# Table work of a fused convolution and FFN kernel placed in three batches, and three moves at the end

## The chip, the cores and the metric

One core of a Trainium2 chip runs the whole program once. The metric is the device time of one launch in microseconds, lower is better. The kernel before takes 198.91 us, the median of three runs (198.63 to 201.58).

## The reference, cut to what matters

The input `x` is (128 rows, 32 heads, 512 positions). Each head has its own causal filter of 512 taps; the rows are masked to a length, filtered, masked again, and go through a linear layer with a small mixture of low-rank experts. The result is added to `x`.

```python
# conditioning: one long filter per head, from 64 complex modes
K = 2.0 * jnp.einsum('hn,hnl->hl', Cs, jnp.exp(dtA[:, :, None] * jnp.arange(512))).real
u_m = u * mask[:, None, :]
y = causal_convolution(u_m, K) + u_m * D[:, None]        # written with rfft/irfft
y = y * mask[:, None, :]
# feed-forward on y, four active experts of rank 8
base = jnp.einsum('bth,oh->bto', y, W_base) + b_base
z = jnp.einsum('bth,erh->bter', y, A)
alpha = softmax(log(prior + 1e-12) + y @ router_W.T + router_b)
out = x + base + sum over experts of alpha * 2 * (z @ B)
```

The filter `K` of a head is separable: its index is `16 * coarse + fine`, so a table of 32 coarse factors and a table of 16 fine factors per mode give all 512 taps by one small matrix product over the modes. That is the "table work" of this document.

## The kernel before, in words

**Layout.** Per head `h` the 512 x 512 Toeplitz matrix `T` of the filter is loaded from a padded copy of the filter in DRAM (`kpad`), as a 128 x 512 tile `t_raw`. Each operand of TensorE is split in two parts that add up to fp32 accuracy: `t_hi` and `u_hi`, `c_hi` (ScalarE, ACT, makes them by a copy with rounding) and `t_lo`, `u_lo` (GpSimd, POOL, by a subtraction; VectorE, DVE, for the first heads) and `c_lo` (DVE). A product takes three matmuls: hi hi, hi lo, lo hi.

**Step.** All five queues go through steps `s`. In step `s` TensorE (PE) runs `convolve(s)` (L903), `ffn(s-1)` bank 1 (second half of the outputs, expert activations and router logits, L921), `turn_z(s-2)` (a transpose of the 98 gated expert activations, L936), three of four blocks of `ffn(s-1)` bank 0, `experts(s-2)` (L943), and the last block. DVE in step `s`: `residual(s-3)` (adds `x`, L750), logits and maximum of head `s-2`, the gating chain to `z_rows`, the mask on the convolution of head `s` (L802), and `c_lo(s)` (L823). ACT in step `s`: the splits of `u` and `t` of head `s+1`, the exponential and the two copies to `z_rows` of head `s-2`, `z_t` of head `s-2` (L515), `c_hi(s)`. POOL: `u_lo` and `t_lo` of head `s+1`. The SP queue issues every DMA, two heads ahead, and stores the output of head `s-3`.

**Joined convolution.** From head `FAR0` on, two of the twelve convolution matmuls (128 columns each) are replaced by one of 256 columns into `far_ps`, and DVE adds its two halves to the result (L777 to L800). Before, `FAR0` is 6.

**Order.** The order in each queue is written out by hand; semaphores with counts are the only ties. Steps 0 to 5 and 30 on are straight-line code, 6 to 29 a loop (`LOOP`, L219, in pairs of steps).

**Table work.** The heads are made in batches: `BATCHES` is heads 0 to 7 and 8 to 31. For a batch the tables need decays (POOL, `decays`, L394, five doublings), the angles of the fine table (DVE, four operations, L597 to L606) and of the coarse table (ACT, one activation per head, or POOL, L373; then DVE, L591 and L594), two sines (ACT, `fine_sines` and `coarse_sines`, L446 and L451), a rotation, a join and two products (DVE, L688 to L697), the products on PE (`k_products`, L849, two matmuls per head in the trace), an addition of `D` on DVE, and stores to `kpad` by SP. The first batch is made before step 0 and bounds the first load of `T`; the second is spread over steps 0 to 5 and must be in `kpad` before the load of `T` of head 8.

**Warm-up.** While PE waits for the first `T` it runs matmuls on a zero tile (`warm_up`, L861).

Of the kernel before, what the change touches and what calls it, by code (L numbers as in the profile page):

```python
# [19 lines left out]
BATCHES = ((0, 8), (8, H))  # L20
MIDDLE = 19
# [6 lines left out]
WARM_UP, FILL, EARLY = 8, 2, 10  # L28
FAR0 = 6
# [35 lines left out]
def s4d_lora_ffn(nc, u_in, x_in, modes_in, d_in, len_in, act_in, wt_in, bias_in, la_in, lb_in, rw_in,  # L65
# [6 lines left out]
    with ExitStack() as ctx:  # L72
# [6 lines left out]
        def sem(name):  # L79
# [95 lines left out]
        late_k_ps = pick_ps[:, 0:(G - 2) * FINE].rearrange("p (g b) -> p g b", b=FINE)  # L175
# [12 lines left out]
        k_stored = [sem(f"k_stored{n}") for n in range(3)]  # L188
        coarse_ready, late_coarse_ready = sem("coarse_ready"), sem("late_coarse_ready")
        first_block_loaded, first_block_hi, first_block_lo = (  # L190
            sem("first_block_loaded"), sem("first_block_hi"), sem("first_block_lo"))
# [27 lines left out]
        LOOP = (3, 15)  # L219
# [15 lines left out]
        def _(sp):  # L235
# [29 lines left out]
            row = kpad[0:1, :]  # L265
# [5 lines left out]
            def store_late_k():  # L271
                sp.wait_ge(k_ready, 3)
                for h in range(GH):
                    rows = kpad[2 * GH + h::GH, P:].rearrange("g (a b) -> a g b", b=FINE)
                    sp.dma_start(rows, k_sb[h * COARSE:(h + 1) * COARSE, 2:, :]).then_inc(k_stored[2], 16)
# [3 lines left out]
            sp.dma_start(t_raw[:, 0, 0:P], bass.AP(row.tensor, row.offset + 1, [[1, P], [1, P]])).then_inc(  # L279
                first_block_loaded, 16)  # L280
            sp.dma_start(t_raw[:, 0, P:], bass.AP(row.tensor, row.offset + 1 + P, [[1, P], [1, L - P]])).then_inc(
                t_loaded[0], 16)
            load_t(1, 1)

            def step(s, p, inner):
                if here(s + 2, inner):
                    sp.wait_ge(u_lo_ready, s + 1)
                    load_u(s + 2, p)
                    sp.wait_ge(t_lo_ready, s + 1)
                    if inner or s == 2:  # L290
                        sp.wait_ge(k_stored[1], 16)
                    if inner:
                        sp.wait_ge(k_stored[2], 16 * GH)
                    load_t(s + 2, p)
# [3 lines left out]
                if not inner and s == 5:  # L298
                    store_late_k()
# [20 lines left out]
        def _(pool):  # L320
# [50 lines left out]
            def coarse_turns(hs, done):  # L371
                count = hs.stop - hs.start
                P_.tensor_tensor(ang_c[:, hs], turn[:, 1, hs].rearrange("p (h o) -> p h o", o=1).broadcast_to([P, count, COARSE]),  # L373
                                 coarse.rearrange("p (o n) -> p o n", o=1).broadcast_to([P, count, COARSE]),
                                 ALU.mult).then_inc(pool_step, 1)
                pool.wait_ge(pool_step, done + 1)
                return P_.tensor_scalar(ang_c[:, hs], ang_c[:, hs], const[:, C_OFF:C_OFF + 1], 1.0, ALU.add, ALU.mult)
# [16 lines left out]
            def decays(first, last, done, widths=(1, 2, 4, 8, 16)):  # L394
                for w in widths:
# [3 lines left out]
                    if first and w == 16:  # L399
                        pool.wait_ge(first_block_lo, 1)  # L400
# [13 lines left out]
            pool.wait_ge(t_lo_ready, 1)  # L414
            coarse_turns(slice(MIDDLE, H), done).then_inc(late_coarse_ready, 1)
            done += 1
            pool.wait_ge(t_lo_ready, 2)

            def split(h, p, inner):
                split_u(h, p)  # L420
                split_t(h, p)

# [4 lines left out]
        def _(act):  # L427
# [49 lines left out]
            act.wait_ge(first_block_loaded, 16)  # L477
            A.activation(t_hi[:, 0, 0:P], t_raw[:, 0, 0:P], ACT.Copy).then_inc(first_block_hi, 1)
            act.wait_ge(t_loaded[0], 16)
            A.activation(t_hi[:, 0, P:], t_raw[:, 0, P:], ACT.Copy).then_inc(t_hi_ready, 1)  # L480
            split_t(1, 1, 16)

            def step(s, p, inner):
# [9 lines left out]
                if (inner or 2 <= h < H) and not behind:  # L493
                    split(h)
# [13 lines left out]
                if behind:  # L508
                    split(s + 1)

# [22 lines left out]
        def _(dve):  # L533
# [165 lines left out]
            late = slice(*BATCHES[1])  # L699

            def late_k_out():
                dve.wait_ge(k_done, 3)
                V.tensor_tensor(k_sb[:, 2:], late_k_ps, d_lag0[:, 2:], ALU.add).then_inc(k_ready, 1)
# [8 lines left out]
            t_f = did(fine_join(hs))  # L712
            after(t_f)
            fine_side(hs).then_inc(table_ready, 1)
            dve.wait_ge(len_loaded, 16)
# [3 lines left out]
            dve.wait_ge(d_loaded, 16)  # L719
            for g in range(2):  # L720
                dve.wait_ge(k_done, g + 1)
                V.tensor_tensor(k_sb[:, g], first_k_ps[g], d_lag0[:, g], ALU.add).then_inc(k_ready, 1)
# [5 lines left out]
            for j in range(J):  # L728
                dve.wait_ge(w_hi_ready, j + 1)
                V.tensor_tensor(w_lo[:, j, 0:L], w_raw[:, j], w_hi[:, j, 0:L].bitcast(f32), ALU.subtract).then_inc(w_ready, 1)  # L730
            dve.wait_ge(w_hi_ready, J + 1)
            V.tensor_tensor(w_lo[:, :, L:], pick_a_ps, w_hi[:, :, L:].bitcast(f32), ALU.subtract).then_inc(w_ready, 1)
            dve.wait_ge(first_block_hi, 1)
            V.tensor_tensor(t_lo[:, 0, 0:P], t_raw[:, 0, 0:P], t_hi[:, 0, 0:P].bitcast(f32), ALU.subtract).then_inc(first_block_lo, 1)
# [5 lines left out]
            dve.wait_ge(t_hi_ready, 1)  # L740
            V.tensor_tensor(t_lo[:, 0, P:], t_raw[:, 0, P:], t_hi[:, 0, P:].bitcast(f32), ALU.subtract).then_inc(t_lo_ready, 1)
            after(t_f)
            fine_rest(late).then_inc(ang_ready, 1)

# [3 lines left out]
            def step(s, p, inner):  # L748
                q = 1 - p
                def residual(h):  # L750
# [16 lines left out]
                if here(s - 3, inner) and not last:  # L767
                    residual(s - 3)
                h = s - 2
                if here(h, inner):  # L770
# [3 lines left out]
                    V.tensor_reduce(neg_max[:, p], logit[:, p], AX.X, ALU.max, negate=True).then_inc(max_ready, 1)  # L774
                    if joined:
# [14 lines left out]
                if last:  # L790
                    residual(s - 3)
                if not inner and s == 2:
                    b_rows = slice(LORA_K - 2, LORA_K)
                    V.scalar_tensor_tensor(lora_b[b_rows, :], lora_b[b_rows, :].bitcast(f32), const[b_rows, C_LAST:C_LAST + 1],
                                           b_raw[b_rows, :], ALU.mult, ALU.add).then_inc(lora_b_ready, 1)
                if here(s, inner):
# [10 lines left out]
                    if not inner and s == 1:  # L807
                        after(table_step[0])
                        coarse_rest(late).then_inc(ang_ready, 1)
                    if not inner and s == 2:  # L810
                        dve.wait_ge(sin_ready, 3)
                        table_step[0] = did(fine_rotate(late))
                    if not inner and s == 3:
# [3 lines left out]
                    if not inner and s == 4:  # L817
                        dve.wait_ge(sin_ready, 4)
                        coarse_side(late).then_inc(table_ready, 1)
                    if not inner and s == 5:  # L820
                        late_k_out()
                    dve.wait_ge(c_hi_ready, s + 1)
                    V.tensor_tensor(c_lo[:, p], conv_ps[:, p], c_hi[:, p].bitcast(f32), ALU.subtract).then_inc(c_lo_ready, 1)  # L823
                if not inner and s == 0:
                    dve.wait_ge(coarse_ready, MIDDLE)
# [213 lines left out]
```

## Time and profile before

| | |
|---|---|
| median of three runs | 198.91 us (198.63 to 201.58) |
| profiled execution | 198.56 us |
| its span, first to last instruction | 196.8 us |
| PE busy | 183.9 us (93% of the span) |
| DVE, ACT, POOL busy | 140.9, 98.4, 94.0 us |
| granted TensorE clock | 1.0 over the span |

The span is what the rows count, from 0 at the first instruction. The profiled execution is 1.76 us longer than its span. A row of the timeline gives start, duration, engine, line, operation, written tile and read tiles, shapes, and in brackets how long the engine sat idle before it and what it waited for. The ends of matmuls are modelled, and consecutive ones overlap, so the start-to-start distance is the cost of one. A row marked PEld is a weight load, which runs beside the matmuls.

### The profile page before, as it was taken

What the parts mean: (1) busy time and instruction counts of PE and PEld (TensorE: products, weight loads), DVE (VectorE), ACT (ScalarE), POOL (GpSimd) and SP (SyncE); (2) the same over time, 40 slices, a digit from 0 to 9 for tenths busy, and PEclk for the clock granted to TensorE, in tenths of its full rate; (3) what the DMA queues carried; (4) which work ended last, traced back from release to release, by engine and by line L of the source; (5) the groups of instructions that cost most, each with busy time, mean ns of one, the idle gap of its engine ahead of it and who ended that gap; (6) DMA issues with size and microseconds to landing.
All of it is one profiled execution on the core that took longest, in us unless ns stands there. A gap on an engine that the chain in (4) does not pass through costs nothing.

```text
span 196.8 us, 4605 instructions
## 1 busy us (share of the span) xinstructions
PE 183.9 (93%) x1336; PEld 174.1 (88%) x1336; DVE 140.9 (72%) x417; ACT 98.4 (50%) x293; POOL 94.0 (48%) x97
## 2 busy tenths in 40 slices
PE   0499899899999999999999999999999999999992
PEld 0368789799999999999999999999999999999981
DVE  4999997877566766667777666676666666667753
ACT  2779467455436544444445555445545544444330
POOL 5549474955244544555555555444444444555000
PEclk9999999999999999999999999999999999999999
DMA  3810484484288767675666566666666665643332
GB/s 112 308 82 14 151 263 114 127 258 153 68 270 281 242 193 218 179 219 170 219 189 199 187 213 205 194 190 202 213 213 213 207 208 184 217 145 107 108 110 107
DMA packets 21093, 35.68 MB, mean 181 GB/s; under 512 B 3498, under 2 KB 4554, under 8 KB 20956
## 3 DMA queue, kind: packets, MB, share of 16 engines
q1 hardware_dynamic: 21084, 35.57, 57.9%
q8 instruction: 4, 0.07, 0.1%
q14 instruction: 5, 0.04, 0.1%
HBM read 27.09 MB, written 8.47 MB: 181 GB/s over the span
## 4 chain that ended last, share of the span: by engine, by line
PE 76%; DVE 17%; ACT 2%; issue 2%; DMA 1%; DVEq 0%
PE ffn_ps L931 45%; PE conv_ps L917 23%; PE ffn_ps L950 4%; DVE w_lo L730 2%; PE zt_ps L941 2%; PE pick_ps L912 2%; DVE conv_ps L802 1%; DVE ang_c L594 1%; DMA modes<-modes_in 1%; DVE o_sb L762 1%; DVE ex_q L564 1%; ACT L498 1%; DVE sin_f L691 1%; DVE sin_f L688 1%; ACT c_hi L523 1%
## 5 line engine op out<-in xcount | busy, mean ns | idle before, releaser
L931 PE MATMUL ffn_ps<-w_hi,c_hi 128*128 128x256 f32 (+1 forms) x256 | 78.4, 306 | 0.7 <-DVE o_sb L762 0.7
L387 POOL TENSOR_TENSOR u_split<-u_raw,u_split 128x512 fp32r<-128x512 f32 x31 | 41.0, 1322 | 75.2 <-ACT u_split L440 75.2
L931 PE MATMUL ffn_ps<-w_hi,c_lo 128*128 128x256 f32 (+1 forms) x256 | 74.0, 289 | 0.0
L931 PE MATMUL ffn_ps<-w_lo,c_hi 128*128 128x256 f32 (+1 forms) x256 | 73.8, 288 | 0.0
L931 PEld LDWEIGHTS ffn_ps<-w_hi,c_hi 128*128 128x128 f32 x256 | 48.1, 188 | 1.2 <-issue 1.0
L931 PEld LDWEIGHTS ffn_ps<-w_lo,c_hi 128*128 128x128 f32 x256 | 48.4, 189 | 0.0
L931 PEld LDWEIGHTS ffn_ps<-w_hi,c_lo 128*128 128x128 f32 x256 | 48.2, 188 | 0.0
L823 DVE TENSOR_TENSOR c_lo<-conv_ps,c_hi 128x512 fp32r<-128x512 f32 x32 | 22.1, 691 | 29.4 <-ACT c_hi L523 29.4
L391 POOL TENSOR_TENSOR t_lo<-t_raw,t_hi 128x512 fp32r<-128x512 f32 x30 | 40.0, 1335 | 0.6 <-ACT t_hi L444 0.6
L917 PE MATMUL conv_ps<-u_split,t_hi 128*128 128x512 f32 (+2 forms) x196 | 38.9, 335 | 0.0
L917 PEld LDWEIGHTS conv_ps<-u_split,t_hi 128*128 128x128 f32 x196 | 31.8, 189 | 2.8
L515 ACT ACTIVATE z_t<-zt_ps 98x128 fp32r<-98x128 f32 x32 | 8.9, 277 | 41.2 <-PE zt_ps L941 41.2
L917 PE MATMUL conv_ps<-u_split,t_lo 128*128 128x512 f32 (+1 forms) x124 | 23.6, 312 | 0.6 <-POOL t_lo L391 0.3
L802 DVE TENSOR_TENSOR conv_ps<-conv_ps,mask 128x512 f32<-128x512 f32 x32 | 22.4, 699 | 1.3 <-PE conv_ps L917 0.3
L917 PEld LDWEIGHTS conv_ps<-u_split,t_lo 128*128 128x128 f32 x124 | 20.8, 188 | 2.4 <-POOL t_lo L391 0.5
L762 DVE TENSOR_TENSOR o_sb<-ffn_ps,x_sb 128x512 f32<-128x512 f32 x31 | 21.4, 689 | 0.1
L444 ACT ACTIVATE t_hi<-t_raw 128x512 fp32r<-128x512 f32 x31 | 19.5, 629 | 2.3 <-DMA t_raw<-kpad 2.3
L498 ACT ACTIVATE expd<-logit,neg_max 128x4 f32<-128x4 f32 x32 | 9.5, 297 | 22.2 <-DVE neg_max L774 22.1
L523 ACT ACTIVATE c_hi<-conv_ps 128x512 fp32r<-128x512 f32 x32 | 18.9, 592 | 3.2 <-DVE conv_ps L802 3.0
L440 ACT ACTIVATE u_split<-u_raw 128x512 fp32r<-128x512 f32 x32 | 20.0, 628 | 0.0
L505 ACT ACTIVATE z_rows<-az 128x32 fp32r<-128x32 f32 x32 | 7.4, 230 | 18.5 <-DVE az L783 18.5
L789 DVE TENSOR_TENSOR z_rows<-az,z_rows 128x32 f32<-128x32 f32 x32 | 8.1, 252 | 11.4 <-ACT z_rows L505 11.4
(140 smaller groups left out, 205.9 us busy)
## 6 DMA issues: line engine op xcount, KB each, us to landing
u_raw<-u_in SPq DMA_DIRECT2D x32, 256.0 KB, 3.4
x_sb<-x_in SPq DMA_DIRECT2D x32, 256.0 KB, 3.0
t_raw<-kpad SPq DMA_DIRECT2D x31, 256.0 KB, 3.7
out<-o_sb SPq DMA_DIRECT2D x31, 256.0 KB, 2.1
w_raw<-wt_in SPq DMA_DIRECT2D x1, 1024.0 KB, 5.5
lb<-lb_in SPq DMA_DIRECT2D x1, 256.0 KB
la<-la_in SPq DMA_DIRECT2D x1, 256.0 KB
out<-o_sb SPq DMA_DIRECT2D x2, 128.0 KB, 1.8
```

The lines of the kernel that those rows point to most:

```text
L387: P_.tensor_tensor(u_lo[:, p], u_raw[:, p], u_hi[:, p].bitcast(f32), ALU.subtract).then_inc(u_lo_ready, 1)
L391: P_.tensor_tensor(t_lo[:, p], t_raw[:, p], t_hi[:, p].bitcast(f32), ALU.subtract).then_inc(t_lo_ready, 1)
L440: A.activation(u_hi[:, p], u_raw[:, p], ACT.Copy).then_inc(u_hi_ready, 1)
L444: A.activation(t_hi[:, p], t_raw[:, p], ACT.Copy).then_inc(t_hi_ready, 1)
L498: nc.scalar.activation(expd[:, p], logit[:, p], ACT.Exp, bias=neg_max[:, p], accum_out=exp_sum[:, p]).then_inc(exp_ready, 1)
L515: nc.scalar.activation(z_t[0:LORA_K, p], zt_ps[0:LORA_K, 0:P], ACT.Copy).then_inc(zt_ready, 1)
L523: nc.scalar.activation(c_hi[:, p], conv_ps[:, p], ACT.Copy).then_inc(c_hi_ready, 1)
L762: V.tensor_tensor(o_sb[:, q].rearrange("p (a n) -> p a n", a=2), ffn_ps[:, q, :, 0:HALF], x_sb[:, q].rearrange("p (a n) -> p a n", a=2), A ...
L802: V.tensor_tensor(conv_ps[:, p], conv_ps[:, p], mask[:, :, :].rearrange("p j b -> p (j b)"), ALU.mult).then_inc(c_ready, 1)
L823: V.tensor_tensor(c_lo[:, p], conv_ps[:, p], c_hi[:, p].bitcast(f32), ALU.subtract).then_inc(c_lo_ready, 1)
L917: mm = nc.tensor.matmul(conv_ps[:, p, d * P:], t[:, p, d * P:(d + 1) * P], u[:, p, 0:L - d * P], start=(n == 0 and d == 0), stop=(n == 2 a ...
L931: mm = nc.tensor.matmul(ffn_ps[:, p, bank, 0:cols.stop - cols.start], cc[:, p, j * P:(j + 1) * P], w[:, j, cols], start=(n == 0 and j == 0 ...
```

## The change: what it does

The heads are made in three batches, 0 to 7, 8 to 15 and 16 to 31, the last spread over steps 4 to 12; eight more steps are straight-line code; the first batch is made in two halves of four heads; the first `T` is one DMA, not two; `FAR0` is 3; the late products have their own place in PSUM; the warm-up matmuls are distributed anew. At the end `residual(29)` stands ahead of `c_lo(31)` on DVE, and `turn_z(31)` ahead of the last three ffn matmuls on PE.

```diff
-BATCHES = ((0, 8), (8, H))
-MIDDLE = 19
+BATCHES = ((0, 8), (8, 16), (16, H))
-WARM_UP, FILL, EARLY = 8, 2, 10
-FAR0 = 6
+WARM_UP, EARLY = 2, 9
+FAR0 = 3
-        late_k_ps = pick_ps[:, 0:(G - 2) * FINE]...
+        late_k_ps = zt_ps[:, P:P + (G - 2) * FINE]...
-        LOOP = (3, 15)
+        LOOP = (7, 15)
 SP
-            sp.dma_start(t_raw[:, 0, 0:P], ...).then_inc(first_block_loaded, 16)
-            sp.dma_start(t_raw[:, 0, P:], ...).then_inc(t_loaded[0], 16)
+            load_t(0, 0)
+                    if not inner and s == 6:
+                        sp.wait_ge(k_stored[2], 16 * GH)
                     if inner:
-                        sp.wait_ge(k_stored[2], 16 * GH)
+                        sp.wait_ge(k_stored[3], 16 * GH)
-                if not inner and s == 5:
-                    store_late_k()
+                if not inner and s == 4:
+                    store_late_k(1)
+                if not inner and s == 12:
+                    store_late_k(2)
 POOL
             def split(h, p, inner):
                 split_u(h, p)
                 split_t(h, p)
+                if not inner and h == 4:
+                    coarse_turns(slice(*BATCHES[2])).then_inc(pool_step, 1)
+                if not inner and h == 5:
+                    coarse_offset(slice(*BATCHES[2])).then_inc(late_coarse_ready, 1)
+                if not inner and h == 6:
+                    pool_done[0] = decays(*BATCHES[2], pool_done[0], (1, 2, 4))
+                if not inner and h == 7:
+                    pool_done[0] = decays(*BATCHES[2], pool_done[0], (8,))
+                if not inner and h == 8:
+                    pool_done[0] = decays(*BATCHES[2], pool_done[0], (16,))
 ACT, before step 0
-            coarse_angles(BATCHES[1][0], MIDDLE - 4)
+            coarse_angles(8, 15)
+            act.wait_ge(t_loaded[0], 16)
+            A.activation(t_hi[:, 0, 0:P], ...).then_inc(first_block_hi, 1)
+            A.activation(t_hi[:, 0, P:], ...).then_inc(t_hi_ready, 1)
             act.wait_ge(picked, 3)
             A.activation(w_hi[:, :, L:], pick_a_ps, ACT.Copy).then_inc(w_hi_ready, 1)
-            coarse_angles(MIDDLE - 4, MIDDLE)
-            ... (the two activations of t_hi of head 0)
             split_t(1, 1, 16)
+            coarse_angles(15, 16)
+            fine_sines(1)
 ACT, in the steps
+                if not inner and s == 1:
+                    act.wait_ge(conv_done, 1)
+                    split_u(2, q, 32)
                 (exponential and z_rows of head s-2)
+                if not inner and s == 8:
+                    fine_sines(2)
                 (z_t of head s-2, c_hi of head s)
-                if not inner and s == 0:
-                    fine_sines(1)
                 if not inner and s == 1:
+                    split_t(2, q, 32)
                     coarse_sines(1)
+                if not inner and s == 8:
+                    coarse_sines(2)
 DVE, before step 0
-            t_f = did(fine_rotate(hs))
-            coarse_side(hs).then_inc(table_ready, 1)
-            ... (join and fine_side of eight heads, mask, then k_sb of both groups)
+            front, back = slice(0, GH), slice(GH, 2 * GH)
+            ... (rotate, coarse_side, join, fine_side of front)
+            ... (rotate, coarse_side, join of back)
+            dve.wait_ge(k_done, 1)
+            V.tensor_tensor(k_sb[:, 0], first_k_ps[0], d_lag0[:, 0], ALU.add).then_inc(k_ready, 1)
+            fine_side(back).then_inc(table_ready, 1)
             ... (mask)
+            dve.wait_ge(k_done, 2)
+            V.tensor_tensor(k_sb[:, 1], ...)
             ... (u_lo of head 0, w_lo of four blocks)
+            ... (t_lo of head 0: first block, then the rest)
             ... (w_lo of the expert columns, then the four fine operations of `late`)
 DVE, in the steps
+                    s == 1: coarse_whole(late), coarse_rest(late)   after the mask
+                    s == 2: both lora_b parts after neg_max(0); fine_rotate(late), fine_join(late) after the mask
+                    s == 3: fine_side(late), coarse_side(late)
+                    s == 4: late_k_out(1) after neg_max; fine_turns(third)
+                    s == 5: fine_offset(third), fine_whole(third)
+                    s == 6: fine_rest(third)
+                    s == 7: coarse_whole(third), coarse_rest(third)
+                    s == 9: fine_rotate(third)
+                    s == 10: fine_join(third), fine_side(third)
+                    s == 11: coarse_side(third)
+                    s == 12: late_k_out(2) after neg_max
+                    if not inner and s == H - 1:
+                        residual(H - 3, p)
                     dve.wait_ge(c_hi_ready, s + 1)
                     V.tensor_tensor(c_lo[:, p], ...)
 PE
             for g in range(2):
+                pe.wait_ge(table_ready, 2 * g + 2)
                 k_products(...)
+                if g == 0:
+                    warm_up(1)
             ... (three warm-ups after three of the four picks, before two after each)
             def turn_z(h, p, inner):
+                if not inner and h == 2:
+                    pe.wait_ge(k_ready, 3)
+                if not inner and h == 10:
+                    pe.wait_ge(k_ready, 4)
 PE, step H
                     experts(s - 2, p, inner)
-                    ffn(s - 1, q, 0, range(2, J), inner)
+                    ffn(s - 1, q, 0, range(2, 3), inner)
+                    turn_z(s - 1, q, inner)
+                    ffn(s - 1, q, 0, range(3, J), inner)
 PE, after the steps
-                if s == 4:
-                    pe.wait_ge(table_ready, 4)
-                    k_products(late_k_ps, 2, G)
+                if s == 3:
+                    pe.wait_ge(table_ready, 6)
+                    k_products(late_k_ps[:, 0:2], 2, 4)
+                if s == 11:
+                    pe.wait_ge(table_ready, 8)
+                    k_products(late_k_ps[:, 2:], 4, G)
```

`late` is now heads 8 to 15 and `third` heads 16 to 31. The lines of DVE in the steps are shortened to what is called in which step; each operation that reads the one before it waits for it.

## Rows read from the trace of the kernel before

**Rows 1.** Page, part 1: busy time, share of the span, instructions.
```profile
PE 183.9 (93%) x1336; PEld 174.1 (88%) x1336; DVE 140.9 (72%) x417; ACT 98.4 (50%) x293; POOL 94.0 (48%) x97
```
**Rows 2.** Stretch of step 29: busy time (instructions) of each engine, clock, DMA.
```profile
172.59:177.80 5.21, 5.21 (x41) 5.06 (x39) 3.61 (x13) 2.54 (x9) 2.53 (x3) 1.00 0.38 121
```
**Rows 3.** Timeline of PE, first ffn to convolution of head 6.
```profile
26.65 0.37 PE L931 MATMUL ffn_ps<-w_hi,c_hi 128*128 128x292 f32 x1
...
35.07 1.41 PE L917 MATMUL conv_ps<-u_split,t_hi 128*128 128x512 f32 x8
...
37.92 0.38 PE L931 MATMUL ffn_ps<-w_hi,c_hi 128*128 128x292 f32 x1 [0.27 <-DVE o_sb L762]
...
41.49 1.38 PE L917 MATMUL conv_ps<-u_split,t_hi 128*128 128x512 f32 x8
...
46.87 0.60 PE L853 MATMUL pick_ps<-amp 128*32 128x16 f32 x48
...
52.82 0.28 PE L912 MATMUL pick_ps<-u_split,t_hi 128*128 128x256 f32 x1
```
**Rows 4.** Timeline of DVE, SP and ACT up to the first mask.
```profile
9.56 0.42 DVE L606 TENSOR_TENSOR ang_f<-ang_f,sin_f 128x256 f32<-128x256 f32 x1
...
14.08 0.29 DVE L694 TENSOR_TENSOR amp<-amp,sin_f 128x128 f32<-128x128 f32 x1
...
15.23 0.26 DVE L722 TENSOR_TENSOR k_sb<-ffn_ps,d_lag 128x16 f32<-128x16 f32 x2 [0.26 <-issue]
...
17.57 0.34 SPq L279 DMA_DIRECT2D t_raw<-kpad  x1
...
21.12 0.55 DVE L597 TENSOR_TENSOR ang_f<-turn,const 128x384 f32<-128x384 f32 x1
...
21.41 0.53 ACT L480 ACTIVATE t_hi<-t_raw 128x384 fp32r<-128x384 f32 x1 [0.62 <-DMA t_raw<-kpad]
...
23.09 0.55 DVE L741 TENSOR_TENSOR t_lo<-t_raw,t_hi 128x384 fp32r<-128x384 f32 x1
...
24.45 0.70 DVE L802 TENSOR_TENSOR conv_ps<-conv_ps,mask 128x512 f32<-128x512 f32 x1
```
**Rows 5.** Timeline of DVE and ACT, late table work in steps 1 and 2.
```profile
27.49 1.80 DVE L594 TENSOR_TENSOR ang_c<-ang_c,sin_c 128x768 f32<-128x768 f32 x1
...
29.32 0.85 ACT L454 ACTIVATE sin_c<-ang_c 128x768 f32<-128x768 f32 x1 [0.38 <-DVE ang_c L594]
30.19 1.28 ACT L498 ACT_TABLE_LOAD   x1
...
31.48 0.30 ACT L498 ACTIVATE expd<-logit,neg_max 128x4 f32<-128x4 f32 x1
```
**Rows 6.** Timeline of ACT, DVE and PE, steps 29 and 30.
```profile
176.34 0.28 ACT L515 ACTIVATE z_t<-zt_ps 98x128 fp32r<-98x128 f32 x1 [1.43 <-PE zt_ps L941]
...
177.13 0.69 DVE L823 TENSOR_TENSOR c_lo<-conv_ps,c_hi 128x512 fp32r<-128x512 f32 x1 [1.09 <-ACT c_hi L523]
...
177.20 0.40 PE L950 MATMUL ffn_ps<-lora_b,z_t 98*128 98x256 f32 x2
...
178.72 0.30 ACT L498 ACTIVATE expd<-logit,neg_max 128x4 f32<-128x4 f32 x1 [0.58 <-DVE neg_max L774]
...
179.89 0.40 DVE L789 TENSOR_TENSOR z_rows<-az,z_rows 128x32 f32<-128x32 f32 x1 [0.30 <-ACT z_rows L505]
...
181.24 0.27 PE L941 MATMUL zt_ps<-const,z_rows 128*98 128x128 f32 x1
```
**Rows 7.** Timeline of DVE and PE, the end.
```profile
187.51 0.68 DVE L762 TENSOR_TENSOR o_sb<-ffn_ps,x_sb 128x512 f32<-128x512 f32 x1
...
188.33 0.37 PE L931 MATMUL ffn_ps<-w_hi,c_hi 128*128 128x292 f32 x1 [0.42 <-DVE o_sb L762]
...
192.50 0.27 PE L941 MATMUL zt_ps<-const,z_rows 128*98 128x128 f32 x1
193.13 0.50 PE L950 MATMUL ffn_ps<-lora_b,z_t 98*128 98x256 f32 x2 [0.37 <-ACT z_t L515]
```

More of the change, by code:

```diff
@@ L492, in step @@
                 behind = not inner and s == 2
-                if (inner or 2 <= h < H) and not behind:
+                if not inner and s == 1:
+                    act.wait_ge(conv_done, 1)
+                    split_u(2, q, 32)
+                elif (inner or 2 <= h < H) and not behind:
                     split(h)
@@ L718, in _ @@
                             ALU.is_gt).then_inc(mask_ready, 1)
[L719 to L722, printed above, removed]
+            dve.wait_ge(k_done, 2)
+            V.tensor_tensor(k_sb[:, 1], first_k_ps[1], d_lag0[:, 1], ALU.add).then_inc(k_ready, 1)
             dve.wait_ge(u_hi_ready, 1)
@@ L749, in step, with residual @@
                 q = 1 - p
-                def residual(h):
+                def residual(h, q):
                     dve.wait_ge(lora_done, h + 1)
@@ L766, in step @@
                 joined = inner or FAR0 <= s < H
-                if here(s - 3, inner) and not last:
-                    residual(s - 3)
+                if here(s - 3, inner) and not last and (inner or s != H):
+                    residual(s - 3, q)
                 h = s - 2
@@ L790, in step @@
                 if last:
[L791 to L795, printed above, removed]
+                    residual(s - 3, q)
                 if here(s, inner):
@@ L812, in step @@
                         table_step[0] = did(fine_rotate(late))
+                        after(table_step[0])
+                        table_step[0] = did(fine_join(late))
                     if not inner and s == 3:
@@ new lines, in step @@
+                    if not inner and s == 6:
+                        after(table_step[0])
+                        fine_rest(third).then_inc(ang_ready, 1)
+                    if not inner and s == 7:
+                        dve.wait_ge(late_coarse_ready, 1)
+                        table_step[0] = did(coarse_whole(third))
+                        after(table_step[0])
+                        coarse_rest(third).then_inc(ang_ready, 1)
+                    if not inner and s == 9:
+                        dve.wait_ge(sin_ready, 5)
+                        table_step[0] = did(fine_rotate(third))
@@ new lines, in step @@
+                    if not inner and s == 10:
+                        after(table_step[0])
+                        table_step[0] = did(fine_join(third))
+                        after(table_step[0])
+                        dve.wait_ge(amp_c_ready, 3)
+                        fine_side(third).then_inc(table_ready, 1)
+                    if not inner and s == 11:
+                        dve.wait_ge(sin_ready, 6)
+                        coarse_side(third).then_inc(table_ready, 1)
+                    if not inner and s == H - 1:
+                        residual(H - 3, p)
@@ L833, in step @@
-                if not inner and s == 2:
-                    after(table_step[0])
-                    table_step[0] = did(fine_join(late))
-            table_step = [0]
             steps(dve, step, 0, H + 3)
@@ L970, in step @@
                     experts(s - 2, p, inner)
-                    ffn(s - 1, q, 0, range(2, J), inner)
+                    ffn(s - 1, q, 0, range(2, 3), inner)
+                    turn_z(s - 1, q, inner)
+                    ffn(s - 1, q, 0, range(3, J), inner)
+                    return
+                if not inner and s == H + 1:
+                    experts(s - 2, p, inner)
                     return
```

116 lines of the change are left out of this document (63 added, 53 removed).

## The prediction

> **What bounds the kernel now.** I read the page's busy times first [rows 1]: PE is busy 93% of the span, the others far less. Then one step of the loop by itself [rows 2]: 5.21 us, PE busy for all of them, DVE 3.61, ACT 2.54, POOL 2.53. So from the loop on PE alone sets the pace, and work that the change moves there costs nothing as long as it fits into idle time and delays no operation that PE waits for. What can be won lies where PE is not full: before its first ffn at 26.65, in step 3, and at the end. Then the timeline of PE [rows 3]. From the first ffn to conv(3), at 35.07, take 8.42. Step 3 runs to 41.49, which is 6.42, 1.21 over a loop step; inside it ffn(2) at 37.92 waits for residual(0) on DVE. Step 4 takes 5.38 up to the late products at 46.87, and from there to the first joined convolution, at 52.82, 5.95: the products cost 5.95 - 5.38 = 0.57. The cause of the long step 3 is in [rows 5]: the batch of 24 heads makes one DVE subtraction last 1.80, the sine waits for it, the table load of the exponential waits for the sine, and exp(0) starts only at 31.48; all that follows in steps 2 and 3 is late.
>
> **Step 1, up to the first ffn: -1.15.** Four table operations on eight heads end at 14.08 + 0.29 = 14.37 [rows 4]; on four heads I take two thirds of their time, some 0.4 less. k_sb of the first group, at 15.23, then stands behind three short operations instead of the mask, so at about 14.7, and the load of T goes out at 17.05 instead of 17.57. One DMA instead of two: the second piece was there at 21.41, 3.84 after the first issue; I take 3.55 for the whole, so T at 20.6 and both parts of t_hi by 21.4 instead of 21.94. The larger part is on DVE: t_lo's rest started at 23.09, behind table operations of 24 heads; now it stands ahead of them, at 21.4. Between it and the mask remain w_lo's columns (0.25) and the four fine operations of eight heads. For 24 heads these took the stretch 21.12 to 24.45 without t_lo, some 2.8; a third is 0.95; the last of them on eight heads took 0.42 in the first batch; I take 1.2. So mask(0) starts at 23.35 instead of 24.45, and from there to the ffn the same chain of mask, t_lo(1) and c_lo(0) takes 2.15 instead of 2.20: first ffn at 25.5. Bounds: 0.5 (T no earlier and table operations slowed by POOL) to 1.6 (T at 20.3, table operations at 0.95). The waits put earlier, for `d_in` and `len_in` on DVE, are for loads issued at the very start; on ACT fine_sines(1) now stands ahead of c_hi(0), but its angles are there before the mask ends. The warm-ups are fewer, with about half a microsecond of idle PE before conv(0); the granted clock before is 1.0 over the whole span, its idle stretches included, so I price that at nothing.
>
> **Step 2, steps 2 to 5: -1.8.** With eight heads the 1.80 subtraction shrinks to about 0.5, the row of that width [rows 4], coarse_sines(1) ends near 27.9, the load near 29.2, and exp(0) is 2.3 earlier, more than the 1.15 by which PE is. Both lora_b parts lie in the wait for it. Then t_lo(3) is there at about 33.9 and residual(0) at 34.6, and conv(3) and ffn(2) need them at 35.1 and 35.7. So step 3 falls to a loop step: -1.21. Next to be late would be t_lo(2) on POOL, with some 0.4 to spare. Bounds: 0.4 of the stall stays, or none. Joining from head 3 makes steps 3 to 5 loop steps of 5.21; step 4 and the rest of step 5 took 11.33 with the products, and now take 10.42 and 0.3 for 16 products: -0.6. The added far operations of DVE are already in the 3.61 of a loop step [rows 2]. conv(6) so starts at 25.5 + 8.42 + 15.63 + 0.3 = 49.85 instead of 52.82: **2.97 earlier**, steps 1 and 2 together.
>
> **Step 3, the third batch: +0.5 on PE, the rest hidden but for ACT.** 32 products after step 11: two thirds of 0.57 and a second change of work, 0.5 (0.4 to 0.9). DVE's pieces in steps 4 to 11 stand between the mask and c_lo, where it waits 1.09 for c_hi [rows 6]. The largest, step 7, is 512 wide twice, about 1.1; at the rate of the 1.80 row it is 1.6, half a microsecond over, and z_rows of the next head (179.89) has 1.1 until PE's transpose (181.24): nothing. POOL idles 2.68 a step [rows 2], two of its splits; no piece is more. SP issues four stores in step 4 and four in step 12 instead of once; at 0.34 each [rows 4] that is 1.4 ahead of loads issued two steps before use: nothing. PE's added waits (table_ready 6 and 8 after steps 3 and 11, k_ready ahead of turn_z(2) and turn_z(10)) hold everything behind them on PE, but each is met 2 us or more earlier. Eight steps more of straight-line code: steps 4 and 5 were such before and show no gap; nothing, 0.4 at most.
>
> **Step 4, two table switches on ACT: +0.8.** fine_sines(2) in step 8 stands between exponentials, so ACT loads the sine table there and the exponential's again ahead of exp(7). In the trace a load takes 1.28, starts 0.02 after the sine ends and is followed at once by the exponential [rows 5]. Laid into the steady step [rows 6]: after the z_rows copies ACT idles 1.43 before z_t(6); a load and a sine of 512 columns (0.63; the 0.85 of 768 columns would scale to 0.57) make it 0.5 late, which experts (at 177.20, with z_t done at 176.62) just cover. c_hi(8) and c_lo(8) are 0.5 late, covered by c_lo's lead. But then come coarse_sines(2) (0.6), the two splits of head 10, and a load, all ahead of exp(7): at about 180.55 instead of 178.72, 1.83 late. z_rows then end that much later than 180.1, and PE's transpose at 181.24 had only some 1.0 in hand: PE waits **0.8**, once. Queued behind the waiting exp on DVE are z_lo(7), the mask of head 9 and c_lo(9); they are 1.8 late, and after PE's own 0.8 the rest lies in the lead of ffn(9). Bounds: nothing (if ACT catches up) to 3.4 (below).
>
> The Trainium skill, "ScalarE: Activation LUTs", section "What ACT_TABLE_LOAD costs", gives a switch 1283 ns of load and 1380 ns of drain, 2.66 us in all, which speaks against a pair of sines between exponentials. The row agrees with the load and shows no drain behind it; by the page's figure the sum below would come out at an estimated +0.7 instead of -2.05. I go by the row.
>
> **Step 5, the end: -0.4.** ffn(31) at 188.33 needs both c_lo(31) and residual(29), the latter at 187.51 to 188.19 [rows 7]. In the other order the same two operations stand one behind the other, and end at the same time unless residual(29) can start before c_hi(31) is done: 0 to 0.1. turn_z(31), at 192.50, moves up by three matmuls, and ACT copies z_t while PE does these three: experts(31), which waited 0.37 at 193.13, finds z_t ready or nearly so: -0.35.
>
> **Sum.** -2.97 + 0.5 + 0.8 - 0.4 = -2.05. The profiled execution took 198.56, its span and 1.76 around it; so 196.5. It lies 0.35 below the median of the runs, and I take 196.7.
>
> **The rivals.**
> - *The switch costs PE nothing*, 17%: ACT is idle for 2.67 of a step [rows 2] and the chain to turn_z has 1.0 in hand. Against it: five operations stand in one queue ahead of exp(7). Then 0.8 less, 195.9.
> - *The start gains little*, 20%: the first T hangs on a store and a load in sequence, whose latencies the change doesn't shorten; POOL and DVE slow each other (the 1.80 row). With 0.5 for step 1 and 0.4 of the stall left, 197.8. For it: the row at 21.41 waits for a DMA. Against: t_lo at 23.09 was late for DVE's sake.
> - *Slower than before: a switch in mid-stream costs ACT twice its load*, 2.57, since the engine empties, 8%. Its place is step 8: z_t(6) is 1.8 late, experts(6) wait 1.2, exp(7) then waits for 1.3 more twice over, and PE loses 3.4 instead of 0.8: 0.55 above before, 199.3. It decides from about 2.3 per switch, where the other 2.85 are used up. Against it: exp at 31.48 follows the load by 0.01. The page named above would have it so.
>
> **How the numbers follow.** Forecast 47%, the rivals 17, 20 and 8, some 8% for what I don't see. The three likeliest cases lie at 195.9, 196.7 and 197.8, each uncertain by some 0.7 (step 1 by 0.5, the stall by 0.4, products and switches); 195.0 to 198.9 holds 8 in 10. About 2%, 4 us, can be told from no change here: faster by more takes 194.9 or less, the hidden switch with every bound on the good side, 9%; slower by more, 202.9, takes several bounds at once, 4%; within it 87%.
>
> **What would show it.** The first ffn at 25.5 (step 1); conv(3) to conv(4) in 5.2 and the products (step 2); two more table loads of 1.28 in steps 8 and 9, and a wait of PE for z_rows of 0.8 in step 9 at turn_z(7) (step 4); no wait of experts(31) for z_t, or 0.1 at most (step 5). It is wrong if conv(6) starts after 51, if PE idles in steps 4 to 7 or 10 to 30, or if step 9 costs over 1.5.

## The result, and the profile after

The changed kernel takes **196.44 us** (median of four runs, 196.28 to 196.52) against 198.99 for the kernel before in the same job (median of four, 198.63 to 201.58). The ratio on record is 0.9884 (95% interval 0.9862 to 0.9905); it is formed of fast runs and not of these medians, since an unchanged kernel is at times slower at a lower clock, as the kernel before was in three of eleven later runs (200.7 at a mean clock of 0.982, the others 198.3 to 198.6 at 0.997 to 1.0). The change is within 2%, and the time lies inside the predicted range, 0.3 below the predicted 196.7. The profiled execution took 196.39, its span is 194.6 (before 196.8), and the granted TensorE clock is 1.0 over the span.

Part 1 of the page answers to [rows 1]: busy us, share of the span, instructions.

```profile
PE 181.9 (93%) x1326; PEld 172.0 (88%) x1326; DVE 144.0 (74%) x441; ACT 100.4 (52%) x294; POOL 92.6 (48%) x102
```

PE is still the bound; DVE and ACT have a little more to do, POOL a little less. Where the 2.2 of span went is read from PE's timeline, which answers to [rows 3]. Columns: start, duration, engine, line, operation. L966 is the first matmul of a joined convolution, so the distance of two such rows is one step.

```profile
25.41 0.37 PE L985 MATMUL ffn_ps<-w_hi,c_hi 128*128 128x292 f32 x1
...
33.82 0.28 PE L966 MATMUL pick_ps<-u_split,t_hi 128*128 128x256 f32 x1
...
37.42 0.29 PE L999 MATMUL zt_ps<-const,z_rows 128*98 128x128 f32 x1
...
39.30 0.32 PE L905 MATMUL zt_ps<-amp 128*32 128x16 f32 x16
39.55 0.38 PE L966 MATMUL pick_ps<-u_split,t_hi 128*128 128x256 f32 x1
...
50.06 0.28 PE L966 MATMUL pick_ps<-u_split,t_hi 128*128 128x256 f32 x1
```

The first ffn starts at 25.41 instead of 26.65, conv(6) at 50.06 instead of 52.82. Step 3 lasts 5.73: a loop step of 5.21, about 0.3 for 16 products, and 0.2 too much, most of it a wait ahead of turn_z(1) (the transpose at 37.42). From conv(4) on every step lasts 5.19 to 5.31 but two: step 9 with 5.67 and step 11, with the 32 products, with 5.64.

Start-up on DVE, SP and ACT, answering to [rows 4]:

```profile
14.36 0.17 DVE L741 TENSOR_TENSOR k_sb<-ffn_ps,d_lag 128x16 f32<-128x16 f32 x1
...
16.71 0.81 SPq L252 DMA_DIRECT2D t_raw<-kpad  x2
...
20.43 0.31 ACT L485 ACTIVATE t_hi<-t_raw 128x128 fp32r<-128x128 f32 x1 [1.31 <-DMA t_raw<-kpad]
...
21.19 0.56 DVE L760 TENSOR_TENSOR t_lo<-t_raw,t_hi 128x384 fp32r<-128x384 f32 x1
...
23.22 0.69 DVE L837 TENSOR_TENSOR conv_ps<-conv_ps,mask 128x512 f32<-128x512 f32 x1
```

k_sb of the first group is 0.87 earlier than in [rows 4], the load of T 0.86, the mask 1.23.

Step 9, timelines of ACT and PE (the bracket is the idle time before the instruction and what ended it):

```profile
62.66 1.28 ACT L459 ACT_TABLE_LOAD   x1
63.95 0.63 ACT L459 ACTIVATE sin_f<-ang_f 128x512 f32<-128x512 f32 x1
...
66.81 1.28 ACT L511 ACT_TABLE_LOAD   x1
68.11 0.30 ACT L511 ACTIVATE expd<-logit,neg_max 128x4 f32<-128x4 f32 x1
...
69.57 0.29 PE L999 MATMUL zt_ps<-const,z_rows 128*98 128x128 f32 x1 [0.30 <-ACT z_rows L519]
```

The forecast pair of loads is there, each followed at once by its function, and so is the wait at turn_z(7). Step 9 is 0.46 longer than a loop step.

Steps 2 and 3 on POOL and DVE, the stretch that the forecast did not foresee:

```profile
30.92 1.30 POOL L386 TENSOR_TENSOR u_split<-u_raw,u_split 128x512 fp32r<-128x512 f32 x1 [2.25 <-ACT u_split L450]
32.17 1.48 POOL L390 TENSOR_TENSOR t_lo<-t_raw,t_hi 128x512 fp32r<-128x512 f32 x1
33.72 1.30 POOL L386 TENSOR_TENSOR u_split<-u_raw,u_split 128x512 fp32r<-128x512 f32 x1
...
36.22 1.05 POOL L372 TENSOR_TENSOR ang_c<-turn,const 128x512 f32<-128x512 f32 x1
...
31.20 1.30 DVE L704 TENSOR_TENSOR sin_f<-sin_f,coef 128x256 f32<-128x256 f32 x1
32.54 1.27 DVE L707 TENSOR_TENSOR sin_f<-sin_f 128x128 f32<-128x128 f32 x1
33.72 0.68 DVE L888 TENSOR_TENSOR c_lo<-conv_ps,c_hi 128x512 fp32r<-128x512 f32 x1
...
36.47 0.85 DVE L828 TENSOR_TENSOR z_rows<-az,z_rows 128x32 f32<-128x32 f32 x1 [0.30 <-ACT z_rows L518]
```

Two small table operations of 256 and 128 elements (rotation and join) last 1.30 and 1.27, and c_lo(2) and z_rows(1) are late behind them. z_rows(1) then takes 0.85 for 32 elements and ends 0.05 after the POOL row at 36.22, the first coarse angles of the third batch; turn_z(1) waits for it.

The end, DVE and PE, answering to [rows 7]:

```profile
185.13 0.69 DVE L789 TENSOR_TENSOR o_sb<-ffn_ps,x_sb 128x512 f32<-128x512 f32 x1 [0.60 <-PE ffn_ps L1008]
185.74 0.68 DVE L888 TENSOR_TENSOR c_lo<-conv_ps,c_hi 128x512 fp32r<-128x512 f32 x1
...
186.53 0.37 PE L985 MATMUL ffn_ps<-w_hi,c_hi 128*128 128x292 f32 x1 [0.32 <-issue]
...
190.33 0.27 PE L999 MATMUL zt_ps<-const,z_rows 128*98 128x128 f32 x1
...
190.97 0.50 PE L1008 MATMUL ffn_ps<-lora_b,z_t 98*128 98x256 f32 x2
```

From ffn(31) to experts(31) it is 4.44 instead of 4.80.

### The profile page after: what moved, and what is told of

Same layout as the page of the kernel before. It is cut to its first block, busy times and chain, and to the rows that moved or that the text cites. A ratio compares the mean times of both kernels' runs of the same rounds, so it can differ in the third digit from the quotient of the medians.

```text
span 194.6 us, 4403 instructions
## 1 busy us (share of the span) xinstructions
PE 181.9 (93%) x1326; PEld 172.0 (88%) x1326; DVE 144.0 (74%) x441; ACT 100.4 (52%) x294; POOL 92.6 (48%) x102
## 4 chain that ended last, share of the span: by engine, by line
PE 80%; DVE 9%; DMA 4%; ACT 3%; issue 2%; DVEq 0%; ACTq 0%; SPq 0%
PE ffn_ps L985 48%; PE conv_ps L971 24%; PE ffn_ps L1008 4%; PE zt_ps L999 2%; PE pick_ps L966 2%; DMA t_raw<-kpad 2%; DMA kpad<-k_sb 1%; DMA modes<-modes_in 1%; DVE ex_q L580 1%; ACT L459 1%; ACT c_hi L538 1%; DVE conv_ps L837 0%; DVE o_sb L789 0%; PE zt_ps L905 0%; DVE t_lo L841 0%
## 5 line engine op out<-in xcount | busy, mean ns | idle before, releaser
L386 POOL TENSOR_TENSOR u_split<-u_raw,u_split 128x512 fp32r<-128x512 f32 x31 | 40.5, 1306 | 74.8 <-ACT u_split L450 74.7
L390 POOL TENSOR_TENSOR t_lo<-t_raw,t_hi 128x512 fp32r<-128x512 f32 x30 | 38.9, 1295 | 0.9 <-ACT t_hi L454 0.9
L971 PE MATMUL conv_ps<-u_split,t_hi 128*128 128x256 f32 (+3 forms) x190 | 38.2, 337 | 0.0
L971 PEld LDWEIGHTS conv_ps<-u_split,t_hi 128*128 128x128 f32 x190 | 31.0, 189 | 2.8
L828 DVE TENSOR_TENSOR z_rows<-az,z_rows 128x32 f32<-128x32 f32 x32 | 9.7, 302 | 10.7 <-ACT z_rows L518 10.7
```

What stands on the lines that cost most here:

```text
L386: P_.tensor_tensor(u_lo[:, p], u_raw[:, p], u_hi[:, p].bitcast(f32), ALU.subtract).then_inc(u_lo_ready, 1)
L390: P_.tensor_tensor(t_lo[:, p], t_raw[:, p], t_hi[:, p].bitcast(f32), ALU.subtract).then_inc(t_lo_ready, 1)
L828: V.tensor_tensor(z_rows[:, p, E * R:2 * E * R], az[:, p], z_rows[:, p, 0:E * R], ALU.subtract).then_inc(z_lo_ready, 1)
L971: mm = nc.tensor.matmul(conv_ps[:, p, d * P:], t[:, p, d * P:(d + 1) * P], u[:, p, 0:L - d * P], start=(n == 0 and d == 0), stop=(n == 2 a ...
```

## The experiments

All but the sixth are variants of the changed kernel; the sixth starts from the kernel before. Experiments 1 to 10 were executed once each, and single times scatter by a few tenths, so their verdicts rest on the traces.

**1. No table switch.** The sines of the third batch become plain copies (the tables of heads 16 to 31 are then not computed).

```diff
-A.activation(sin_f[:, :, hs], ang_f[:, :, hs], ACT.Sin, ...)   # sin_c likewise
+A.activation(sin_f[:, :, hs], ang_f[:, :, hs], ACT.Sin if n < 2 else ACT.Copy, ...)
```

> The changed kernel with the two sines of heads 16 to 31 replaced by copies of the same size, so no table is switched in steps 8 and 9 (the filter values of these heads are not computed). Theory, the switch: exp(7) starts near 66.6 instead of 68.11, turn_z(7) doesn't wait, and step 9 (conv(9) to conv(10)) falls from 5.67 to 5.21; span 194.1 instead of 194.6. Rival, the width of the sines or DVE's pieces set step 9: it stays above 5.5.

195.85, span 194.1; step 9 lasts 5.23. ACT and PE in steps 8 and 9:

```profile
64.11 0.28 ACT L530 ACTIVATE z_t<-zt_ps 98x128 fp32r<-98x128 f32 x1 [1.05 <-PE zt_ps L999]
...
66.49 0.30 ACT L511 ACTIVATE expd<-logit,neg_max 128x4 f32<-128x4 f32 x1
...
69.02 0.27 PE L999 MATMUL zt_ps<-const,z_rows 128*98 128x128 f32 x1
```

With the two sine-shaped activations but no load, 1.05 of ACT's idle time ahead of z_t(6) remains and exp(7) starts 0.92 into its step, as in the loop step of [rows 6]. So the activations cost nothing here, and two loads less the remaining idle time, 2 x 1.28 - 1.05 = 1.51, is how late exp(7) is in the changed kernel (2.43 into the step, 68.11 after a start of 65.68). The switch costs PE 0.44 to 0.46.

**2. exp(7) ahead of the splits.** In step 9 ACT makes exp(7) first, then the split of u of head 10, the two copies of z, and the split of T.

```diff
-                elif (inner or 2 <= h < H) and not behind:
+                elif (inner or 2 <= h < H) and not behind and (inner or s != 9):
                     split(h)
                 ... (exponential)
+                    if not inner and s == 9:
+                        act.wait_ge(conv_done, s)
+                        split_u(s + 1, q, 8 * (s + 1 - q) + 16)
                 ... (two copies to z_rows)
+                if not inner and s == 9:
+                    split_t(s + 1, q, 8 * (s + 1 - q) + 16)
```

> The switches stay, but in step 9 the splits of head 10 on ACT go behind exp(7) and behind the z_rows copies. Theory, the queue ahead of exp(7) is the price and a switch is 1.28 without a drain: exp(7) at about 67.1, 0.5 late, which the lead of turn_z(7) covers; step 9 5.21, span 194.1. Rival 1, the splits are late in turn: conv(10) or its t_lo part waits 0.3 or more in step 10. Rival 2, a switch costs 2.6 or more in all: exp(7) at 68 or later, step 9 above 5.6.

196.25; step 9 still lasts 5.62: missed. exp(7) is early enough (66.96), yet the transpose is not. POOL, DVE and PE:

```profile
67.95 1.30 POOL L386 TENSOR_TENSOR u_split<-u_raw,u_split 128x512 fp32r<-128x512 f32 x1 [5.15 <-ACT u_split L450]
...
68.14 1.17 DVE L833 TENSOR_TENSOR z_rows<-az,z_rows 128x32 f32<-128x32 f32 x1 [0.30 <-ACT z_rows L521]
...
69.40 0.29 PE L1004 MATMUL zt_ps<-const,z_rows 128*98 128x128 f32 x1 [0.23 <-issue]
```

The edit moved POOL's subtraction to just ahead of DVE's z_rows(7), which in the changed kernel takes 0.19 (at 69.28) and here 1.17, ending 0.06 after POOL's operation. The same thing as in step 2.

**3. Half the width.** Rotation and join of step 2 on four of their eight heads (the other four are left unrotated).

```diff
-table_step[0] = did(fine_rotate(late))     # fine_join likewise
+table_step[0] = did(fine_rotate(slice(8, 12)))
```

> Rotation and join of the second batch in step 2 on four of its eight heads only (the other four stay unrotated). In the changed kernel they last 1.30 and 1.27, for 256 and 128 elements. Theory, an operation of DVE on two SBUF operands is held until POOL's running operation ends: still 1.1 to 1.3 each, c_lo(2) near 33.7, step 3 (conv(3) to conv(4)) 5.7. Rival, each element is slower while POOL runs: 0.65 each, c_lo(2) near 33.15, step 3 near 5.55.

196.54; step 3 lasts 5.74, as before the edit. DVE at half the width:

```profile
31.31 1.18 DVE L704 TENSOR_TENSOR sin_f<-sin_f,coef 128x128 f32<-128x128 f32 x1
32.53 1.20 DVE L707 TENSOR_TENSOR sin_f<-sin_f 128x64 f32<-128x64 f32 x1
```

Half the elements save about 0.1 each. What sets the duration is POOL: its operations end at 32.35 and 33.64, DVE's at 32.49 and 33.73. The rival, a slower rate per element, is refuted.

**4. The join one step later.**

```diff
     s == 2:  table_step[0] = did(fine_rotate(late))
-             after(table_step[0])
-             table_step[0] = did(fine_join(late))
     s == 3:  after(table_step[0])
+             table_step[0] = did(fine_join(late))
+             after(table_step[0])
```

> The join of the second batch moves from step 2 to step 3 on DVE, where POOL is idle. Theory: c_lo(2) near 33.15 instead of 33.72, z_lo(1) half a microsecond earlier, turn_z(1) no longer waits, step 3 5.55 instead of 5.73, span 194.4. Rival: the tables come later and PE waits for them ahead of the products after step 3, so step 3 stays at 5.7 or grows.

196.22; step 3 lasts 5.52, turn_z(1) starts at 37.25 without a wait. DVE:

```profile
35.92 0.41 DVE L828 TENSOR_TENSOR z_rows<-az,z_rows 128x32 f32<-128x32 f32 x1 [0.30 <-ACT z_rows L518]
...
37.18 0.28 DVE L707 TENSOR_TENSOR sin_f<-sin_f 128x128 f32<-128x128 f32 x1
```

In its new place, where POOL does nothing from 37.29 on, the same join takes 0.28 instead of 1.27. The rotation stays where it was and still lasts 1.31. So moving the held join alone gives back the 0.21 of step 3: z_rows(1) comes at 35.92 instead of 36.47, ahead of POOL's coarse angles (36.24 to 37.29 in this run), and takes 0.41. Moving that POOL operation instead was not tried.

**5. DVE's old order with the small batch.** t_lo's rest behind three of the four fine operations, the expert columns of w_lo ahead of t_lo's first block.

```diff
-            (t_lo first block; t_lo rest; w_lo expert columns; four fine operations)
+            (w_lo expert columns; t_lo first block; three fine operations; t_lo rest; the fourth)
```

> The changed kernel with DVE's old order ahead of step 0: the columns of w_lo, the first block of t_lo, three fine operations, then the rest of t_lo. Theory, DVE's order matters, by the width of these operations for eight heads: mask(0) near 23.65 instead of 23.22, first ffn near 25.85 instead of 25.41. Rival, the arrival of T or the sum of DVE's work sets it: first ffn within 0.1 of 25.41.

197.27; the first ffn starts at 26.33, 0.92 later than in the changed kernel, twice what I expected. DVE and PE:

```profile
21.55 0.31 DVE L758 TENSOR_TENSOR w_lo<-ffn_ps,w_hi 128x144 fp32r<-128x144 f32 x1 [1.75 <-ACT w_hi L488]
...
22.11 0.50 PE L939 MATMUL conv_ps<-u_split,t_lo 128*128 128x512 f32 x1 [0.34 <-DVE t_lo L760]
```

I had counted t_lo's rest alone. But ACT now makes the expert columns of w_hi behind t_hi, so a w_lo that stands ahead of t_lo's first block holds DVE until 21.55, and the first matmul with t_lo starts at 22.11 instead of 21.42: 0.69, of which 0.18 is T's later arrival in this run.

**6. The kernel before with the new order alone.**

```diff
-            (w_lo expert columns; t_lo first block; ... ; t_lo rest)
+            (t_lo first block; t_lo rest; w_lo expert columns; ...)
```

> The kernel before with the new order alone: t_lo of head 0 ahead of the columns of w_lo and the fine operations of 24 heads. Theory, the order pays only with the small batch, since DVE now waits for t_hi (21.94) and still has 2.8 of table operations ahead of mask(0): mask(0) near 25.3 instead of 24.45, first ffn near 27.4 instead of 26.65. Rival, the order is what was won: first ffn near 25.5.

200.10 against 198.42 for the kernel before; the first ffn starts at 28.14 (before 26.65), 1.49 later where I had expected 0.75. DVE and PE:

```profile
22.51 1.24 DVE L597 TENSOR_TENSOR ang_f<-turn,const 128x384 f32<-128x384 f32 x1
...
25.95 0.69 DVE L802 TENSOR_TENSOR conv_ps<-conv_ps,mask 128x512 f32<-128x512 f32 x1
...
27.29 0.87 PE L917 MATMUL conv_ps<-u_split,t_lo 128*128 128x512 f32 x4 [2.64 <-DVE t_lo L806]
```

t_lo's rest ends 1.3 earlier than in [rows 4], but the table work of 24 heads, 3.4 with an operation of 1.24 (0.55 in [rows 4]; here POOL works beside it from 22.45 to 23.34), now stands whole between it and the mask. So the order pays with the small batch (experiment 5) and costs with the large one.

**7. The first batch in one piece.** Eight heads at once, the mask ahead of k_sb.

```diff
-            (front: rotate, coarse, join, fine; back: rotate, coarse, join; k_sb[0]; back: fine; mask; k_sb[1])
+            (all: rotate, coarse, join, fine; mask; k_sb[0]; k_sb[1])
```

> The changed kernel with the tables of the first batch on eight heads at once and the mask ahead of k_sb. Theory, the chain of k_sb, store and load of T sets the start: k_sb near 15.1 instead of 14.36, T 0.6 later, first ffn near 26.0 instead of 25.41. Rival, DVE's table operations set it and the halves are hidden: first ffn within 0.1 of 25.41.

198.63; the first ffn starts at 27.63, 2.2 later. T's load goes out at 17.48 instead of 16.71, and t_hi starts 0.8 later; that is what I had expected. The rest is in the stretches of PE, one us each (busy time and instructions of PE, PEld, DVE, ACT, POOL, then the granted clock, DMA share, GB/s):

```profile
20.00:21.00 1.00, 0.64 (x2) 0.20 (x2) 0.02 (x1) 0.00 (x0) 0.00 (x0) 1.00 0.81 303
21.00:22.00 1.00, 0.31 (x1) 0.34 (x2) 0.30 (x2) 0.77 (x3) 0.00 (x0) 0.78 0.53 205
22.00:23.00 1.00, 1.00 (x3) 0.81 (x3) 0.97 (x3) 0.96 (x3) 0.31 (x1) 0.50 0.02 8
...
24.00:25.00 1.00, 1.00 (x6) 1.00 (x6) 0.10 (x1) 0.42 (x1) 0.00 (x0) 0.52 0.78 156
```

PE idled 1.05 before conv(0), with the warm-ups unchanged, and the granted clock went to 0.50, the lower of its two levels (1.2 GHz), for some 3 us. conv(0) takes 3.44 (21.69 to 25.13) where the changed kernel needs 1.92: 1.52, and with the 0.8 of T, less 0.1 in conv(1), that is the 2.2. So the halves and the place of the mask, which this edit moves together, are worth about 0.8 without the clock. That the longer wait brought the lower clock is not shown: this is one execution, and in experiment 6 PE idled 2.64 (the row at 27.29) with the clock at 1.00 before and after. One piece with more warm-ups was not tried.

**8. turn_z(31) last again.**

```diff
-                    ffn(s - 1, q, 0, range(2, 3), inner)
-                    turn_z(s - 1, q, inner)
-                    ffn(s - 1, q, 0, range(3, J), inner)
+                    ffn(s - 1, q, 0, range(2, J), inner)   # turn_z behind it
```

> The changed kernel with turn_z(31) behind all ffn matmuls again. Theory: experts(31) wait for z_t as before, 4.80 after the first matmul of ffn(31) instead of 4.44, span 0.36 longer. Rival, it is hidden by the residuals or the last stores: span the same.

196.63; from ffn(31), at 186.42, to experts(31) it is 4.80 again:

```profile
191.22 0.50 PE L1008 MATMUL ffn_ps<-lora_b,z_t 98*128 98x256 f32 x2 [0.37 <-ACT z_t L530]
```

**9. residual(29) behind c_lo(31) again.**

```diff
-                    if not inner and s == H - 1:
-                        residual(H - 3, p)      # back to its place in the next step
```

> The changed kernel with residual(29) behind c_lo(31) again. Theory, the two stand one behind the other either way: ffn(31) 0.09 later against experts(29) (1.93 instead of 1.84 after them), span up by 0.1 at most. Rival, the order is worth a whole operation: 0.6.

196.53; experts(29), at 184.72, to ffn(31), at 186.66, is 1.94 instead of 1.84: 0.1, by the trace alone.

**10. Joining from head 6.**

```diff
-FAR0 = 3
+FAR0 = 6
```

> The changed kernel with the joined convolution from head 6 on, as before. Theory: steps 3 to 5 take 0.1 more each on PE, less the wait of 0.17 in step 3 if DVE's lighter step removes it: conv(6) at 50.2 to 50.35 instead of 50.06. Rival, joining early costs DVE more than it saves PE: conv(6) before 50.0.

196.58; conv(6) starts at 50.21 instead of 50.06, and the last joined convolution at 181.50 instead of 181.31. Three joined convolutions are worth 0.15 to 0.2.

**11. Experiments 2 and 4 together.**

> The changed kernel with both moves: splits of head 10 behind exp(7), and the join in step 3. Theory: the two waits of PE lie seven steps apart and add: 0.46 and 0.17 less, span 194.0, time 195.8, ratio to the kernel before 0.985. Rival, one of them is given back: 196.2 or more.

196.07 (median of five, 196.02 to 196.40), ratio to the kernel before 0.9875 (0.9856 to 0.9894), span 194.2. Step 3 lasts 5.52, as expected, but step 9 5.60 instead of 5.21, since z_rows(7) is held and takes 1.16, as in experiment 2.

**12. The join later, and both splits of step 9 behind z.**

```diff
-                behind = not inner and s == 2
+                behind = not inner and s in (2, 9)
```

> The two edits of the run before, but in step 9 both splits of head 10 stand behind exp(7) and its two copies of z. Theory (the gain in step 9 was lost because POOL's subtraction of u, released by the first split at 67.95, held DVE's z_rows(7) for 1.17 instead of 0.19): POOL now starts about 68.8, z_rows(7) ends near 68.3, before PE's transpose at 68.9; step 9 falls from 5.60 to 5.2 or 5.25, the span from 194.2 to 193.8, the time to about 195.7. Rival 1 (the second table load itself, not DVE, keeps the transpose late): step 9 stays at 5.6 and the time at 196.1. Rival 2 (the splits, now later, make convolution 10 wait for the lower part of T): step 9 falls and step 10 grows by as much, time 196.0 to 196.4.

196.01 (median of six, 195.78 to 197.44), ratio 0.9857 (0.9799 to 0.9915, too wide to rank it), span 194.2. Step 9 falls to 5.22, as the theory said; but step 10 grows from 5.21 to 5.45, neither for the reason nor by the whole amount of rival 2. POOL, DVE and PE:

```profile
68.69 1.29 POOL L386 TENSOR_TENSOR u_split<-u_raw,u_split 128x512 fp32r<-128x512 f32 x1 [6.02 <-ACT u_split L450]
69.94 1.75 POOL L390 TENSOR_TENSOR t_lo<-t_raw,t_hi 128x512 fp32r<-128x512 f32 x1
...
72.89 1.29 POOL L390 TENSOR_TENSOR t_lo<-t_raw,t_hi 128x512 fp32r<-128x512 f32 x1
...
68.01 0.19 DVE L828 TENSOR_TENSOR z_rows<-az,z_rows 128x32 f32<-128x32 f32 x1 [0.30 <-ACT z_rows L518]
...
69.05 1.48 DVE L704 TENSOR_TENSOR sin_f<-sin_f,coef 128x512 f32<-128x512 f32 x1
...
73.20 1.02 DVE L828 TENSOR_TENSOR z_rows<-az,z_rows 128x32 f32<-128x32 f32 x1 [0.30 <-ACT z_rows L518]
...
74.32 0.29 PE L999 MATMUL zt_ps<-const,z_rows 128*98 128x128 f32 x1
```

z_rows(7) takes 0.19 as intended. Then the two engines hold each other in turn: the rotation, at 69.05, is held by POOL's u_lo; POOL's t_lo, at 69.94, by the rotation (1.75 instead of 1.29); so POOL is still at head 11's t_lo when z_rows(8) comes, which takes 1.02, and turn_z(8) starts 0.2 late. By median and span experiments 11 and 12 both lie some 0.4 below the changed kernel, but in other jobs, and the intervals of the three ratios overlap; their own difference, 0.06, is less than runs scatter.

## Why the prediction was right, point by point

The time, 196.4 for 196.7 forecast, came out by the main case; three of the five terms held, and two were missed by about 0.3 each, in opposite directions. That the total came so close is therefore in part luck.

- **Step 1** (-1.15): -1.24. k_sb at 14.36 was a little earlier than the 14.7 assumed, T's load at 16.71 than 17.05, t_hi at 20.43 than 20.6; the mask came at 23.22 for 23.35. That the shorter warm-up costs nothing held, the clock being 1.0 after 0.52 of idle PE; I had priced no fall of the clock at all, and in experiment 7, which waits 1.05 at this place, one cost 1.5. Put back, the order of t_lo and w_lo costs 0.92, 0.18 of it T's later arrival in that run (experiment 5).
- **Step 2** (-1.8): -1.52, the first miss. exp(0) starts 2.55 earlier (28.93 for 31.48; 2.3 was forecast), but "step 3 falls to a loop step: -1.21" failed by 0.21. I looked for the next late piece on POOL, in t_lo(2); it was z_rows(1) on DVE, behind the rotation and the join that I had left out of DVE's path as small. Experiments 3 and 4 show it: POOL sets their duration, and away from POOL the join takes 0.28. The rest of the miss is step 4, which lasts 5.30 behind the products, not 5.21. The trace before had signs of such holds. In [rows 5] the 1.80 subtraction began while POOL's u_lo ran, and in [rows 6] z_rows takes 0.40 for 32 elements and ends 0.05 after POOL's t_lo:

```profile
27.18 1.29 POOL L387 TENSOR_TENSOR u_split<-u_raw,u_split 128x512 fp32r<-128x512 f32 x1 [0.89 <-ACT u_split L440]
...
178.95 1.29 POOL L391 TENSOR_TENSOR t_lo<-t_raw,t_hi 128x512 fp32r<-128x512 f32 x1
```

I read the 1.80 as a matter of 24 heads. Of it 0.98 passed before u_lo ended at 28.47, which fits a hold; no experiment varied this row.

- **Step 3** (+0.5): 0.43 in step 11 and 0.10 in step 12, 0.53. The cover for SP and the straight-line code held, and DVE's pieces of the third batch cost PE nothing. For POOL I had written that it idles two splits a step and "no piece is more"; that counted its time and not the engine beside it, since its first piece, at 36.22, is what holds z_rows(1).
- **Step 4** (+0.8): 0.46, the second miss. Place, waiting instruction and mechanism were as written. exp(7) was 1.51 late and not 1.83: I added durations of the rows, while consecutive ACT operations overlap by about 0.1 each (the sine of 0.63 is followed 0.54 later), so the sines were covered whole (experiment 1). The lead was 1.07, as taken.
- **Step 5** (-0.4): -0.36 for turn_z(31) and -0.09 for residual(29); experiments 8 and 9 each give its part back.

The sum of the measured parts is -1.24 - 1.52 + 0.53 + 0.46 - 0.45 = -2.22; the span went from 196.8 to 194.6. Of the rivals, the free switch would have given 195.9 and is refuted by step 9 (5.67, and 5.23 without the loads, experiment 1); the weak start by the first ffn at 25.41; the double price of a load by the row at 68.11, 0.02 after its load ends.

The Trainium skill, "ScalarE: Activation LUTs", section "What ACT_TABLE_LOAD costs", states a drain of 1380 ns beside the load. In this kernel no load of the three late ones has anything of the kind behind it: the next activation starts 0.01 to 0.02 after the load ends. The two loads of the switch cost PE 0.46 together; the measurement decides.

## What to carry to other kernels

When work is moved into idle time of VectorE, look not only at its own width but at what GpSimd runs beside it: here a small operation with both inputs in SBUF lasted until the GpSimd operation that it met had ended. The table switch between two exponentials cost only what its loads exceeded the idle time of ScalarE and the lead of the reader; count start to start, not by durations. And shortening one step of such an order moves the meeting of the two engines to the next (experiments 2 and 12), so a cure has to be looked at over several steps.

## What the runs showed of the hardware

**VectorE held by GpSimd.** z_rows, 32 elements wide with both inputs in SBUF, takes 0.19 alone and 0.85, 1.02 and 1.17 when a GpSimd operation runs as it starts; it ends 0.05, 0.04 and 0.06 after that. A 128-wide join takes 0.28 or 1.27. c_lo(2), of which one input lies in PSUM, starts with GpSimd's operation at 33.72 and is not held: it takes 0.68. GpSimd is held in turn: 1.75 for 1.29 (experiment 12). The Trainium skill, "SBUF — State Buffer", section "Who interferes with whom", says that a VectorE instruction with two SBUF inputs contends with a GpSimd instruction that reads SBUF, and that whichever issues first blocks the other until it is done. The rows agree.

**The granted clock and one wait.** After 0.52 us of idle PE ahead of conv(0) the clock stayed at 1.0 in the changed kernel. In experiment 7 PE idled 1.05 there and the clock was then at 0.50 (1.2 GHz) for some 3 us, so that with T 0.8 later the first ffn came 2.2 later. In experiment 6 PE idled 2.64 ahead of the last matmuls of conv(1) and the clock stayed at 1.0. So the length of one wait does not tell by itself whether the clock falls; what decided it in experiment 7 stays open.
